# Eight cross-attention projections as two rounded passes over a weight split made on ScalarE and VectorE

**Profile.** One profiled execution on the slowest core, in us unless ns is written; L12 is line 12 of the kernel. 1 busy time (PEld: TensorE's weight loads), 2 busy tenths in 40 slices (PEclk: granted clock), 3 DMA queues, 4 the chain that ended last, 5 costly groups with the idle time before them and its releaser, 6 DMA issues.

```text
span 379.8 us, 6019 instructions; the slowest of 8 cores (377.7 to 379.8 us)
## 1 busy us (share of the span) xinstructions
PE 363.5 (96%) x2100; PEld 301.3 (79%) x2100; DVE 230.9 (61%) x592; ACT 204.2 (54%) x416; POOL 119.6 (31%) x112
## 2 busy tenths in 40 slices
PE   5989999998999999989999999999999989999997
PEld 4446776886765677678889999997999979999995
DVE  2498947653594668784754455336443645677976
ACT  1246656643757866674777557448564683131110
POOL 2314648648255554684003012003120134300000
PEclk9999999999999999999999999999999999999999
DMA  7996271840574331026796424333527259999500
GB/s 179 270 305 156 50 201 28 210 122 0 86 196 135 110 112 55 3 82 128 156 235 167 123 81 123 82 81 76 134 74 210 57 146 290 306 333 328 157 2 13
DMA packets 21021, 53.18 MB, mean 140 GB/s; under 512 B 2816, under 2 KB 8064, under 8 KB 20864
## 3 DMA queue, kind: packets, MB, share of 16 engines
q1 hardware_dynamic: 20992, 52.80, 50.9%
HBM read 52.58 MB, written 0.21 MB: 139 GB/s over the span
## 4 chain that ended last, share of the span: by engine, by line
PE 80%; DVE 6%; ACT 6%; DMA 4%; issue 2%; POOL 2%; SPq 0%; POOLq 0%; ACTq 0%
PE banks L1456 16%; PE banks L215 14%; PE banks L1431 11%; PE banks L1703 8%; PE banks L630 5%; PE banks L1442 5%; PE banks L1712 4%; PE banks L974 4%; PE banks L665 2%; DMA inv_dev<-deviation_rows 2%; DMA w<-w_dram 2%; PE banks L1467 1%; ACT c_P L1261 1%; PE banks L1482 1%; PE banks L659 1%
## 5 line engine op out<-in xcount | busy, mean ns | idle before, releaser
L1370 DVE TENSOR_TENSOR PT_lo<-banks,PT_hi 125x512 fp32r<-125x512 f32 x42 | 27.7, 685 | 35.9 <-ACT PT_hi L1274 35.9
L1456 PE MATMUL banks<-PT_hi,c_c_hi 125*128 125x256 f32 (+1 forms) x144 | 44.4, 308 | 1.0 <-ACT c_UT L1287 0.8
L1274 ACT ACTIVATE PT_hi<-banks 125x512 fp32r<-125x512 f32 x42 | 23.9, 596 | 36.3 <-PE banks L1442 36.3
L1456 PE MATMUL banks<-PT_lo,c_c_hi 125*128 125x256 f32 (+1 forms) x144 | 43.3, 301 | 0.0
L1456 PE MATMUL banks<-PT_hi,c_c_lo 125*128 125x256 f32 (+1 forms) x144 | 43.3, 300 | 0.0
L199 DVE TENSOR_REDUCE kss<-sq 125x4 f32<-125x512 f32 x48 | 32.3, 679 | 13.6 <-ACT sq L173 13.5
L1331 POOL TENSOR_TENSOR c_c_lo<-sq,c_c_hi 125x768 fp32r<-125x768 f32 x8 | 14.7, 1847 | 72.5 <-ACT c_c_hi L1307 72.5
L173 ACT ACTIVATE sq<-banks 125x512 f32<-125x512 f32 x48 | 28.7, 601 | 15.9 <-PE banks L215 15.7
L191 POOL TENSOR_TENSOR krs<-kss,mhalf 125x16 f32<-125x16 f32 x12 | 36.3, 3024 | 1.0
L1431 PE MATMUL banks<-cT_hi,q_hi 128*128 128x500 f32 x84 | 34.2, 408 | 0.0
L1431 PE MATMUL banks<-cT_hi,q_lo 128*128 128x500 f32 x84 | 32.9, 391 | 0.0
(11 more groups left out here) (278 smaller groups left out, 870.1 us busy)
## 6 DMA issues: line engine op xcount, KB each, us to landing
w<-w_dram SPq DMA_DIRECT2D x24, 512.0 KB, 6.8
stageT<-ctxT_dram SPq DMA_DIRECT2D x15, 250.0 KB, 7.2
w_in_q<-w_dram SPq DMA_DIRECT2D x7, 512.0 KB, 6.5
d_w<-w_dram SPq DMA_DIRECT2D x14, 256.0 KB, 13.3
d_w<-w_dram SPq DMA_DIRECT2D x6, 512.0 KB, 14.2
sq<-ctx_dram SPq DMA_DIRECT2D x8, 375.0 KB
stageT<-proj_w_dram SPq DMA_DIRECT2D x9, 256.0 KB, 6.7
spare<-attn_wo_dram SPq DMA_DIRECT2D x4, 512.0 KB, 7.4
```

The costliest lines, as they stand in the source:

```text
L1370: dve.tensor_tensor(k.PT_lo[0:TT_C, at[0], at[1], :], turned_at(i, r), k.PT_hi[0:TT_C, at[0], at[1], :].bitcast(F32), ALU.subtract).then_i ...
L1456: ins = pe.matmul(mixed_at(n, kc), c[:, j, kc * 128:(kc + 1) * 128], p[0:TT_C, slots(n), j, :], start=j == 0 and t == 0, stop=j == NT_C - ...
```

**Starting point.**

| | us |
|---|---|
| median of 3 runs (lowest, highest) | 381.07 (380.62, 382.6) |
| the profiled execution | 381.59 |
| its span, slowest of 8 cores (all cores) | 379.8 (377.7 to 379.8) |
| TensorE matmuls busy | 363.5 (96%) |
| VectorE busy | 230.9 (61%) |
| ScalarE busy | 204.2 (54%) |
| GpSimd busy | 119.6 (31%) |

**Task.**

```python
# x: 16 sequences of 56 rows of 256; ctx_2048: 16 x 1500 x 256
x = x + attn(layernorm(x))          # 16 heads of 128, rotary, signed softmax
x = x + xattn(layernorm(x), ctx)    # below
x = x + experts(layernorm(x))       # 16 experts, top 4

def _fp8_linear_pertensor(x, wq, w_scale, in_scale):
    xq = _div_clamp_fp8(x, in_scale)            # clamp, bf16, fp8 and back
    return jnp.einsum('bsi,oi->bso', xq * in_scale, wq) * w_scale
# in xattn: ln_out = _ln(hidden_states); d = 128, g = 8 groups, 2 heads per group
q  = _ln(_fp8_linear_pertensor(ln_out, wq, ...))     # 16 heads
k  = _ln(_fp8_linear_pertensor(ln_out, wk, ...))     # 8 heads
v  = _fp8_linear_pertensor(ln_out, wv, ...)          # 8 heads
core = _gqa(q, k, v)
qx = _ln(_fp8_linear_pertensor(ln_out, wqx, ...))    # 16 heads, against the context
kx, vx = split(cond @ w_kv_x.T); kx = _ln(kx)
xout = _gqa(qx, kx, vx)
out = quantised(concat(core, xout)) @ wproj.T
```

**Patch.** The first eight cross projections (k, q and v; not x) take another form. Each weight chunk is multiplied by the input scale and written as a rounded upper part (ScalarE, `split_hi`) and the rest of it, rounded too (VectorE, `split_lo`). The projection is then two f32r passes, quantised input times upper part and times rest, summed in the same bank. The quantised inputs of k, q and v are kept as f32r and no longer multiplied by the scale. The parts lie in three pairs of buffers in the place of the later query tensor. The splits of chunks 0 to 2 are placed in the attention phase at times 12.3, 13.3 and 14.3, those of chunks 3 to 7 at 2.4 and 2.2 chunks ahead of their projection. A weight buffer of these chunks is free for the next load when its split is done. Some semaphores are shared between phases, and a staging buffer moves to the end of the query tensor.

```diff
 def load_weights(sp, k, c):
-    wait(sp, k.projected, c - NW + 1)
+    if NA <= c - NW < NA + NSPLIT:
+        sp.wait_ge(k.w_lo_done, c - NW - NA + 1)
+    else:
+        wait(sp, k.projected, c - NW + 1)
     sp.dma_start(k.w[c % NW][:], k.d_w[c]).then_inc(k.w_loaded[c % NW], 16)
...
+    def split_hi(self, act, c):
+        k = self.k
+        slot, n = (NA + c) % NW, (NA + c) // NW + 1
+        act.wait_ge(k.w_loaded[slot], 16 * n)
+        if c == 0:
+            act.wait_ge(k.scales_done, 1)
+        if c >= NPAIR:
+            act.wait_ge(k.projected, NA + c - NPAIR + 1)
+        scale = k.in_scale[:, X_SOURCE[X_CHUNKS[c][0]], :]
+        for kc in range(KC):
+            ins = act.activation(k.pair_hi[c % NPAIR][:, kc, :], k.w[slot][:, kc, :], ACT.Copy, scale=scale[:, kc:kc + 1])
+        ins.then_inc(k.w_hi_done, 1)
+
+    def split_lo(self, dve, c):
+        k = self.k
+        slot = (NA + c) % NW
+        dve.wait_ge(k.w_hi_done, c + 1)
+        scale = k.in_scale[:, X_SOURCE[X_CHUNKS[c][0]], :]
+        for kc in range(KC):
+            ins = dve.scalar_tensor_tensor(k.pair_lo[c % NPAIR][:, kc, :], k.w[slot][:, kc, :], scale[:, kc:kc + 1],
+                                           k.pair_hi[c % NPAIR][:, kc, :].bitcast(F32), ALU.mult, ALU.subtract)
+        ins.then_inc(k.w_lo_done, 1)
...
+A_WEIGHT_SPLITS = (12.3, 13.3, 14.3)
...
-    steps = [(-3, "turn_x", 0), (A_SCALES, "scales", 0)] + [(time, name, n) for name, times in A_CONTEXT.items() for n, time in enumerate(times)]
+    steps = [(at + lag, name, c) for c, at in enumerate(A_WEIGHT_SPLITS) for name, lag in (("w_hi", 0.0), ("w_lo", 0.1))]
+    steps += [(-3, "turn_x", 0), (A_SCALES, "scales", 0)] + [(time, name, n) for name, times in A_CONTEXT.items() for n, time in enumerate(times)]
...
+X_SPLIT_FIRST, X_WEIGHT_SPLITS = len(A_WEIGHT_SPLITS), {"w_hi": -2.4, "w_lo": -2.2}
...
+    steps += [(c + lag, name, c) for c in range(X_SPLIT_FIRST, NSPLIT) for name, lag in X_WEIGHT_SPLITS.items()]
...
-        xq = sb("xq", [128, 4, KC, T2])
+        xq_r, xq = sb("xq_r", [128, 3, KC, T2], F32R), sb("xq", [128, KC, T2])
...
                 if step == "source_s":
 
                     i = X_SOURCE[sources[n]]
-                    act.wait_ge(xq_rounded, n + 1)
-                    for kc in range(KC):
-                        ins = act.mul(xq[:, i, kc, :], xq[:, i, kc, :], k.in_scale[:, i, kc:kc + 1])
-                    ins.then_inc(xq_done, 1)
+                    if sources[n] == "x":
+                        act.wait_ge(xq_rounded, n + 1)
+                        for kc in range(KC):
+                            ins = act.mul(xq[:, kc, :], xq[:, kc, :], k.in_scale[:, i, kc:kc + 1])
+                        ins.then_inc(xq_done, 1)
...
                 if step == "project":
                     kind, j = X_CHUNKS[n]
-                    pe.wait_ge(xq_done, sources.index(kind) + 1)
-                    weights_there(pe, k, NA + n)
+                    if kind == "x":
+                        pe.wait_ge(xq_done, 1)
+                        weights_there(pe, k, NA + n)
+                    else:
+                        pe.wait_ge(xq_rounded, sources.index(kind) + 1)
+                        pe.wait_ge(k.w_lo_done, n + 1)
...
-                    for kc in range(KC):
-                        ins = pe.matmul(k.pj[n % 2], xq[:, X_SOURCE[kind], kc, :], k.w[(NA + n) % NW][:, kc, :],
-                                        start=kc == 0, stop=kc == KC - 1)
+                    if kind == "x":
+                        terms = [(xq[:, kc, :], k.w[(NA + n) % NW][:, kc, :]) for kc in range(KC)]
+                    else:
+                        source = xq_r[:, sources.index(kind)]
+                        terms = [(source[:, kc, :], w[n % NPAIR][:, kc, :]) for w in (k.pair_hi, k.pair_lo) for kc in range(KC)]
+                    for i, (x, w) in enumerate(terms):
+                        ins = pe.matmul(k.pj[n % 2], x, w, start=i == 0, stop=i == len(terms) - 1)
                     ins.then_inc(projected, 1)
```

More of the change, by code:

```diff
@@ L85 @@
 NSLOT, PC = 4, 3
+NSPLIT, NPAIR = 8, 3
 def wait(eng, sem, n):
@@ L268, in load_weights, with __init__ @@
 def load_weights(sp, k, c):
-    wait(sp, k.projected, c - NW + 1)
+    if NA <= c - NW < NA + NSPLIT:
+        sp.wait_ge(k.w_lo_done, c - NW - NA + 1)
+    else:
+        wait(sp, k.projected, c - NW + 1)
     sp.dma_start(k.w[c % NW][:], k.d_w[c]).then_inc(k.w_loaded[c % NW], 16)
+class WeightSplits:
+    def __init__(self, k):
+        self.k = k
+    def split_hi(self, act, c):
[19 more added lines that the diff above has]
+        ins.then_inc(k.w_lo_done, 1)
 def weights_there(pe, k, c):
@@ L375, in attention_phase @@
     keys = KeyUnits(k)
+    splits = WeightSplits(k)
     with ExitStack() as ctx:
@@ L385, in attention_phase @@
         xn, xT = sb("xn", [T2, C]), sb("xT", [128, KC, T2])
-        b_raw, b_r = sb("b_raw", [HOT, CH]), k.q_lo[0:HOT].rearrange("p k b s -> p (k b s)")[:, 0:CH]
+        b_raw, b_r = sb("b_raw", [HOT, CH]), k.q_lo[0:HOT].rearrange("p k b s -> p (k b s)")[:, KC * B * NH * S - CH:]
         wo = [k.spare[0][:, j * HC * C:(j + 1) * HC * C].rearrange("p (h c) -> p h c", h=HC) for j in range(2)]
@@ L404, in attention_phase @@
         wk_turned, wk_turn_read = sig("wk_turned"), k.wk_turn_read
-        normed, x_turned, x_copied = k.normed, k.x_turned, sig("x_copied")
+        normed, x_turned, x_copied = k.normed, k.x_turned, k.x_copied
         biased_done, cosined, crossed_done, tok_done = sig("biased_done"), sig("cosined"), sig("crossed_done"), sig("tok_done")
@@ L459, in scalar @@
                     act.activation(wk_quarter(k.wk_hi, n), wk_quarter(wk_raw, n), ACT.Copy).then_inc(k.wk_hi_done, 1)
+                if step == "w_hi":
+                    splits.split_hi(act, n)
                 if step == "ctx_hi":
@@ L562, in vector @@
                                                 k.vec[:, X_OUT[kind]:X_OUT[kind] + 1], None, ALU.mult)
+                        if i == 3:
+                            ins.then_inc(k.scales_done, 1)
                         dve.reciprocal(k.in_rec[:, X_SOURCE[kind], :], k.vec[:, X_IN[kind]:X_IN[kind] + KC])
@@ L603, in vector @@
                     dve.tensor_tensor(k.x[:], k.po, k.x[:], ALU.add).then_inc(added, 1)
+                if step == "w_lo":
+                    splits.split_lo(dve, n)
                 if step == "k_sums":
@@ L766, in cross_phase @@
         turned, turned_read = sig("turned"), sig("turned_read")
-        q_made, q_hi_done, qb_made, qb_done = sig("q_made"), sig("q_hi_done"), sig("qb_made"), k.qb_done
+        q_made, q_hi_done, qb_done = sig("q_made"), sig("q_hi_done"), k.qb_done
         scored, biased, exped, smoothed = sig("scored"), sig("biased"), sig("exped"), sig("smoothed")
@@ L815, in scalar @@
                     if n == 0:
-                        act.wait_ge(x_copied, KC)
+                        act.wait_ge(x_copied, 1 + KC)
                     for kc in range(KC):
@@ L909, in vector @@
                     dve.wait_ge(xy_done, n + 1)
-                    quantise(dve, link, xq[:, X_SOURCE[sources[n]]], xy[:, n], xw[:], xm[:]).then_inc(xq_rounded, 1)
+                    quantise(dve, link, xq[:] if sources[n] == "x" else xq_r[:, n], xy[:, n], xw[:], xm[:]).then_inc(xq_rounded, 1)
                     dve.wait_ge(xq_rounded, n + 1)
@@ L929, in vector @@
                 if step == "offset_read":
-                    dve.wait_ge(qb_made, 1)
+                    dve.wait_ge(k.qb_made, 1)
                     dve.tensor_copy(k.qb[:, 0:len(OFFSETS[0])], qb_at).then_inc(qb_done, 1)
@@ L981, in tensor @@
                     if i == 0:
-                        pe.wait_ge(x_copied, KC)
+                        pe.wait_ge(x_copied, 1 + KC)
                     for h in range(HC):
@@ L1001, in tensor @@
                             ins = pe.matmul(qb_at[:, at:at + 1], query_rows(k, i), k.vec[:, V_KXLB:V_KXLB + 1], start=True, stop=True)
-                        ins.then_inc(qb_made, 1)
+                        ins.then_inc(k.qb_made, 1)
                     for kc in range(KC):
@@ L1158, in context_phase @@
         p_used, projected, added = sig("p_used"), sig("projected"), sig("added")
-        offsets_made = sig("offsets_made")
         k.projected_out = added
@@ L1387, in read_offsets @@
             def read_offsets(n):
-                dve.wait_ge(offsets_made, n + 1)
+                dve.wait_ge(k.qb_made, n + 2)
                 dve.wait_ge(scored, 3 * (n + 3))
@@ L1489, in offsets @@
                     ins = pe.matmul(offsets_at[n][:, at:at + 1], query_rows(k, i), k.vec[:, V_KXLB:V_KXLB + 1], start=True, stop=True)
-                ins.then_inc(offsets_made, 1)
+                ins.then_inc(k.qb_made, 1)
             for step, n in order:
@@ L1764, in decoder_layer @@
         k.wk_turn_read, k.attended, k.quantised = sig("wk_turn_read"), sig("attended"), sig("core_quantised")
-        k.qb_done = sig("qb_done")
```

(7 more changed lines are left out.)

**Predicted.** The prediction took TensorE to bound most of the chain from about 108 to 162 us. Of 4.6 us saved there, 2.3 us were to remain, plus a few tenths from ScalarE: about 2.6 us, so 378.5 us, range 375.8 to 382.0.

**Effect.** Run time went up by 2.4%.

The changed kernel takes 390.39 us (median of 4 runs, 389.7 to 391.8) against 381.09 us before (380.62 to 382.6): ratio 1.0238, 95% interval 1.0218 to 1.0258, so it is slower by 9.3 us.

The account below looks back on a forecast made before the run.

Parts of the forecast that it names:

- Three chunks' worth falls into attention, which has room: Attention phase: the added ScalarE and VectorE split steps of three chunks fit in there, with no cost counted.
- A projection as two rounded passes: Cross projections, first eight chunks: four rounded matmuls take 0.95 us instead of 1.72 us, 0.77 us less each on TensorE.
- the 4.6 us saved on TensorE: Cross phase: six of the eight changed projections lie on the chain of waits, 6 x 0.77 = 4.6 us.
- the 2.3 us that I took off 4.6: Cross phase: projections 2 to 4, with splits still running, give almost nothing; projections 5 to 7 give their full 2.3 us.
- ScalarE's step: Split work per chunk: two ScalarE copies of about 0.60 us, two VectorE subtractions of about 0.69 us; 1.2 and 1.4 us.
- ScalarE has no time left there: Between projections 0 and 5: ScalarE's work per 4.5 us chunk rises from 3.3 to 4.5 us, delaying evictions TensorE needs.
- ScalarE's three rescaling steps: ScalarE: three small rescaling steps go away, which gives a few tenths of a us.
- The other side: Cross phase: five splits each delay an eviction by 1.2 us, 6 us against 4.6 us gained, giving 382.5 us.
- The forecast of 2.6 us won: Whole kernel: the sum of the gains is about 2.6 us, giving 378.5 us, with chance 0.58 of faster.

**Why the prediction was wrong.**

**Main cause.** The changed kernel takes 390.39 us against 381.09 us, and most of the 9.3 us arises in the attention phase, where the splits of weight chunks 0 to 2 were put: from the addition of head group 1 on VectorE to the transposes that open the cross phase on TensorE (the attention stretch below) a core takes 39.21 us instead of 30.94 us, on all eight cores 39.2 to 40.3 us. Most of this is one kind of wait. VectorE works through a fixed list, and in it a lower part, which needs ScalarE's upper part, stands ahead of softmax steps that are ready. With the three lower parts at their places and of their size, but made from weights long there, so that VectorE never stands at them, the stretch took 33.3 us and the kernel 1.0061 times the time before (1.0041 to 1.0082) instead of 1.0238: 5.9 of 8.3 us are that wait and what follows from it. With the lower parts moved late in the phase and ScalarE's upper parts left in place, the kernel took 1.0129 times the time before, and the stretch 34.2 to 37.2 us, the longer the more ScalarE had to wait for the weights of chunk 1 (0 to 1.77 us).

**"Three chunks' worth falls into attention, which has room": wrong, and this is the step that failed.** The prediction put these splits at nothing and looked for the whole effect between 108 and 162 us. Measured, they cost 8.3 us. Without VectorE's waits 2.3 us of this was left: most of the cost is not the added work but the place at which it must wait for another engine. VectorE stood 4.43 us at the first lower part, while the row sum behind it was ready, and TensorE was idle for 4.71 us. The evidence for this danger was in the hand-set times: the lower part has time 12.4, the row sum of head group 2, in the kernel before, 7 + 5.44 = 12.44. Moving that one step behind the sum took the kernel from ratio 1.0238 to 1.0159. Moving all three splits, upper and lower parts, late in the phase made VectorE stand 5.08 us at another place and left a stretch of 36.9 to 38.0 us. In the Trainium skill, "PSUM — Partial Sum Buffer", section "Engine vs sequencer instructions", VectorE's queue is called strict FIFO; by that rule ready work behind a waiting step stays there, and the trace agrees with those 4.43 us.

**A projection as two rounded passes needs 0.95 us instead of 1.72 us: right.** Measured 0.93 to 0.94 us against 1.72 us.

**Of the 4.6 us saved on TensorE, half is lost again in the cross phase while splits still run: the form right, the size off.** With the five splits of the cross phase left out, the stretch from the opening transposes to projection x0 (chunk 8) took 44.15 us on a core at full clock, 3.85 us less than the 48.00 us before. With them it took 47.15 us. So of 3.85 us the splits eat 3.0 us, not the 2.3 us that I took off 4.6, and 0.85 us is left. The starts of the projections show where: on core 3 of the changed kernel projection 5 starts 33.61 us after the opening, 0.66 us later than before, so up to there nothing is won, and projections 5 to 7 then win 1.5 us, not 2.3. ScalarE's step took 0.72 us where I had 0.60, VectorE's 0.75 where I had 0.69; the nearest operations read from PSUM, these read from SBUF and apply a scale per partition. That ScalarE has no time left there agrees with the trace: on core 3 it was busy for all 10 us from 130 to 140 us (columns PE, PEld, DVE, ACT, POOL busy, PEclk):

```profile
130.00:140.00 10.00, 8.35 (x50) 6.72 (x50) 7.83 (x25) 10.00 (x32) 6.42 (x7) 1.00 0.31 105
```

VectorE was busy for 9.0 of the 10 us before that, and how much of the 3.0 us is its share stays open; the two parts were only left out together. The few tenths that I put down to ScalarE's three rescaling steps were not measured alone.

**The granted clock: not considered.** It was full before, and the prediction took it so without a word. Longer waits of TensorE can cost twice, as the stretch from 120 to 130 us of the changed kernel shows on core 7 and then on core 3 (PE, PEld, DVE, ACT, POOL busy, PEclk):

```profile
120.00:130.00 10.00, 7.20 (x23) 5.41 (x23) 8.96 (x37) 8.09 (x19) 3.69 (x5) 0.68 0.54 186
...
120.00:130.00 10.00, 6.75 (x34) 4.87 (x33) 9.01 (x32) 8.07 (x18) 4.51 (x7) 1.00 0.53 177
```

Both cores were idle for 2.8 us ahead of the same transposes. On core 7 the clock went from 2.4 to 1.2 GHz for part of it, and the cross stretch took 48.77 us; core 3 kept 2.4 GHz and took 47.15 us. This 1.6 us more than eats the 0.85 us that was left. Only core 3 kept the full clock there; the mean was 0.83 on five cores, with cross stretches of 47.35 to 47.62 us, and 0.66 and 0.68 on cores 6 and 7. The time of the kernel is that of its slowest core, so a clock that falls on some cores counts. The Trainium skill, "TensorE: Matmul & The Clock Gate", section "What's actually happening", ties the clock to how busy the engine has been lately; the trace agrees in the attention phase of core 7, where after 4.71 us of idle time key matmuls started 0.43 us apart until 79 us and 0.23 us apart afterwards.

**The other side, that each of the five splits in the cross phase delays an eviction by its whole 1.2 us and the kernel takes 382.5 us: too small and in the wrong phase.** Even there the cross stretch did not get longer on a core at full clock (47.15 us against 48.00 us). A fixed order did make the loss, but VectorE's and in attention. The range of 375.8 to 382.0 us rested on the cross phase alone. The forecast of 2.6 us won would have failed without VectorE's waits too: that kernel took 382.8 us against 380.45 us, since attention still costs 2.3 us and the cross phase gives back at most 0.9.

**What stays open.** Without any wait of VectorE at the three lower parts the attention stretch is still 2.3 us longer than before, and it stays so when ScalarE's wait for the transfer of chunk 1 is taken away as well (33.30 us). In the run without VectorE's waits the trace points to the second pair of lower parts, which took 3.98 us from 69.11 us on instead of 1.40 us, while GpSimd made its key subtractions from 69.59 to 71.88 us. The Trainium skill, "SBUF — State Buffer", section "SBUF: two separate sides", states that a VectorE operation with two SBUF inputs and a GpSimd operation exclude each other for a whole instruction; the trace agrees, with 2.6 us lost here. That this is what makes up the 2.3 us was not tried alone, and the kernel with the lower parts late speaks for a share of the other added steps: its lower parts, at later places, took 1.40 us each, and its attention stretch was still 34.2 us where ScalarE had no wait for the transfer.

**What to carry to other kernels.**

In a kernel with fixed order on each engine, a new step is priced by when its input is there, not only by its duration and the engine's busy share. For each inserted step that waits for another engine, look up what stands right behind it in the list, when that became ready, and when the producer really gets to the input; give producer and consumer different places. Then look for the next wait in the queue of the producer, which the first one may have hidden. And where one engine's work is moved to two others, price it on the stretch in which they have to follow, with the granted clock of the slowest core in view.

**What the runs showed of the hardware.**

- Rounded matmuls of 512 columns follow one another every 0.23 us at 2.4 GHz and every 0.43 us at 1.2 GHz. After a gap of 4.71 us on core 7 the slow pace held for six key matmuls, from 76.3 to 79 us (mean granted clock 0.61 from 76 to 80 us).
- The same gap of 2.8 us on TensorE (2.79 to 2.84 us), in one execution, was followed by the lower clock for part of the stretch from 120 to 130 us on seven cores (means 0.66 to 0.83) and not on the eighth (1.00).
- A VectorE subtraction with two SBUF inputs (two instructions, 1.40 us) took 3.60 to 3.98 us where it met GpSimd's pair of subtractions with two SBUF inputs, and ended 1.2 us after that pair.
- A ScalarE copy of 128x512 from SBUF with a scale per partition took 0.72 us against 0.60 us for an eviction of 125x512 from PSUM without one.
